# Scan over 64 blocks: values, tanh, residual and its statistics at other places of the block

### What is the reference?

```python
def step(buf, q_i):                    # buf: the last 64 rows of values
    ki = concatenate([buf, zeros((B, 1, D))], axis=1)
    alpha = softmax(einsum('bwd,d->bw', q_i[:, None, :] * ki, w2_w) + w2_b[0], axis=1)
    v_i = einsum('bwd,bw->bd', ki, alpha)
    return concatenate([buf[:, 1:, :], v_i[:, None, :]], axis=1), v_i
_, vs = scan(step, feature[:, :64, :], qs)         # B=4, T=2048, D=256
v_local = concatenate([feature[:, :64, :], vs])
y = tanh(v_local) * feature + feature
x = layernorm(x + (layer_norm(y) * ln_g + ln_b))
...
x = layernorm(x + moe_ffn(x))          # 8 experts, top 2, hidden 1024
```

### Which lines change?

In the notes of the code, `k` is the sweep. TensorE: the values of block n-1, whose two halves stood behind the sweeps (one before the flag's matmul, one after the next block's first sweep), are done two blocks late, both halves behind the constants of sweep 2 of block n. ScalarE: tanh goes from behind sweep 1 to behind sweep 2. VectorE: the residual (`ln_y`) goes from sweep 2 to behind sweep 4 (the slot ahead of the fifth sweep), its statistics from there to the block's end, between the flag's copy and the copy of the next block's rows. GpSimd: `keep_x1` goes ahead of the inverse deviation of the residual.

```diff
@@ GpSimd, scan_block
+                if row(n, 3):
+                    keep_x1(n - 3)
                 if row(n, 2):
                     inv_std(0, n - 2)
-                if row(n, 3):
-                    keep_x1(n - 3)
@@ TensorE, sweeps
                     const_b(k, Asb[p])
+                    if k == 2:
+                        if not isinstance(n, int) or n > 2:
+                            hold(pe, "pe", th_done, n - 2)
+                        values(n - 2, p, 0)
+                        values(n - 2, p, 1)
                     if k == 3 and prep:
                         prep_shift(n)
@@ TensorE, scan_block
                 if prep:
                     next_old0_a(1 - p)
-                hold(pe, "pe", th_done, n - 1)
-                values(n - 1, 1 - p, 0)
                 pe.reg_mov(left, PAIRS)
                 if row(n, 4):
                     pe.wait_ge(lg_kept, n - 2)
                 next_start(n, p, prep, c)
-                values(n - 1, 1 - p, 1)
@@ TensorE, before the blocks
-            values(0, 0, 0)
-            values(0, 0, 1)
@@ TensorE, after the blocks
-                if row(n, 1):
-                    hold(pe, "pe", th_done, n - 1)
-                    values(n - 1, 1, 0)
-                    values(n - 1, 1, 1)
+                if row(n, 2):
+                    hold(pe, "pe", th_done, n - 2)
+                    values(n - 2, n % 2, 0)
+                    values(n - 2, n % 2, 1)
@@ ScalarE, scan_block
-                    if k == 1:
+                    if k == 2:
                         tanh(n - 2)
@@ VectorE
             def next_rows(n, p, prep, c):
-                flag_out(c)
                 if prep:
                     old1_rows(p, c + 1)
@@ VectorE, scan_block
-                    if k == 2:
-                        ln_y(n - 2)
                     if k == 3 and row(n, 3):
                         ln_stats(n - 3, 1, z)
                     if k == 4:
-                        ln_stats(n - 2, 0, y)
+                        ln_y(n - 2)
                 c = checks(v, n, extra)
                 compare(c, p)
                 v.reg_mov(left, PAIRS)
+                flag_out(c)
+                ln_stats(n - 2, 0, y)
                 next_rows(n, p, prep, c)
```

### What did one profiled run look like?

One profiled execution on the slowest core, in us unless ns is written; L12 is line 12 of the kernel. 1 busy time (PEld: TensorE's weight loads), 2 busy tenths in 40 slices (PEclk: granted clock), 3 DMA queues, 4 the chain that ended last, 5 costly groups with the idle time before them and its releaser, 6 DMA issues.

```text
span 2126.1 us, 38998 instructions
## 1 busy us (share of the span) xinstructions
PE 1765.4 (83%) x11511; PEld 1467.0 (69%) x11511; DVE 1058.8 (50%) x3179; ACT 641.2 (30%) x1515; POOL 724.2 (34%) x1170
## 2 busy tenths in 40 slices
PE   5699999999999999999387999999999999990000
PEld 4577787888888888888165888787878788880000
DVE  2234445444444444444596445555454544444665
ACT  2422233333333333333101444333344334430000
POOL 1112244334334444433206131323132331106876
PEclk9866777777777777777698999999999999995555
DMA  5500000000000000000001121212122121106444
GB/s 131 135 25 1 10 10 10 10 10 10 10 10 10 10 10 10 10 10 10 11 0 40 43 86 40 81 48 82 56 75 80 46 82 53 40 21 183 126 131 123
DMA packets 81657, 100.40 MB, mean 47 GB/s; under 512 B 16985, under 2 KB 71074, under 8 KB 81442
## 3 DMA queue, kind: packets, MB, share of 16 engines
q1 hardware_dynamic: 69282, 65.75, 9.9%
q0 software_dynamic: 12288, 33.57, 5.6%
HBM read 65.74 MB, written 33.56 MB: 47 GB/s over the span
## 4 chain that ended last, share of the span: by engine, by line
PE 76%; issue 8%; POOL 7%; DVE 5%; ACT 2%; DMA 1%; ACTq 0%; POOLq 0%; DVEq 0%; SPq 0%
PE bank L509 73%; POOL wbuf L487 5%; PE bank L578 2%; DVE h_low L1398 1%; ACT h_high L1056 1%; DVE w_low L1386 1%; PE bank L849 1%; ACT arena L911 1%; PE bank L675 0%; POOL rstd_out L500 0%; DVE dT_high L1376 0%; DVE dT_low L1379 0%; DMA bqcol<-in_L_attn_wq_b 0%; ACT Ein L959 0%; DVE dT L1309 0%
## 5 line engine op out<-in xcount | busy, mean ns | idle before, releaser
L509 PE MATMUL bank<-w_both,h_high 128*128 128x512 f32 x1024 | 368.8, 402 | 25.5 <-DVE h_low L1398 13.4
L1061 ACT ACTIVATE arena<-bank,b1T 128x512 f32<-128x512 f32 x256 | 176.6, 690 | 542.5 <-PE bank L509 542.4
L1398 DVE TENSOR_TENSOR h_low<-arena,h_high 128x512 fp32r<-128x512 f32 x256 | 197.7, 784 | 233.8 <-ACT h_high L1056 233.6
L462 POOL DMA_INDIRECT stage<-x_rows,slot_token x128 | 138.0, 1078 | 511.7 <-PE bank L849 382.5
L509 PE MATMUL bank<-w_both,h_low 128*128 128x256 f32 x1024 | 288.8, 282 | 0.0
L509 PE MATMUL bank<-Asb,cst 128*128 128x97 f32 (+1 forms) x1164 | 258.3, 356 | 0.0
L509 PEld LDWEIGHTS bank<-w_both,h_high 128*128 128x128 f32 x1024 | 193.9, 189 | 74.8 <-DVE h_low L1398 18.1
L509 PEld LDWEIGHTS bank<-Asb,cst 128*128 128x128 f32 x1164 | 234.6, 275 | 0.4 <-issue 0.4
L509 PE MATMUL bank<-dT_high,w_high 128*128 128x512 f32 x512 | 200.9, 392 | 5.3 <-POOL w_both L455 3.4
L509 PE MATMUL bank<-dT_high,w_low 128*128 128x512 f32 x512 | 200.8, 392 | 0.0
L509 PE MATMUL bank<-dT_low,w_high 128*128 128x512 f32 x512 | 200.6, 392 | 0.0
(11 more groups left out here) (175 smaller groups left out, 2943.0 us busy)
## 6 DMA issues: line engine op xcount, KB each, us to landing
wbuf<-in_L_ffn_w SPq DMA_DIRECT2D x16, 1024.0 KB, 7.9
expert_out<-orow SPq DMA_DIRECT2D x32, 512.0 KB, 2.9
stage<-in_L_attn_feature SPq DMA_DIRECT2D x64, 128.0 KB, 2.5
x_rows<-xs SPq DMA_DIRECT2D x16, 512.0 KB
out<-stage SPq DMA_DIRECT2D x64, 128.0 KB, 2.7
xs<-x_rows SPq DMA_DIRECT2D x8, 512.0 KB, 8.9
stage<-x_rows,slot_token POOLq DMA_INDIRECT x128, 2.9
wbuf<-expert_out,slot_get POOLq DMA_INDIRECT x128, 3.0
```

Of the source, the lines that this page charges most:

```text
L462: pool.indirect_dma_start(stage[j % 2][:, t, :], None, x1d, bass.IndirectOffsetOnAxis(ap=slot_token[:, n:n + 1], axis=0), bounds_check=NT ...
L509: return pe.matmul(o, l, r, start=start, stop=stop, **kw)
L1061: act.activation(h_raw[:, m, :], ps_h[m % len(ps_h)][:], ACT.Relu, bias=b1T[:, bass.ds(e, 1), m:m + 1].rearrange("p o m -> p (o m)")).then ...
L1398: v.tensor_tensor(h_low[:, m, :], h_raw[:, m, :], h_high[:, m, :].bitcast(F32), ALU.subtract).then_inc(h_ready, 1)
```

### How long did it take before?

| what | value |
|---|---|
| time, median of 3 runs | 2134.09 us (2130.87 to 2135.55) |
| the profiled execution: its own time | 2127.96 us |
| the profiled execution: its span | 2126.1 us |
| TensorE busy, matmuls | 1765.4 us, 83% of the span |
| VectorE busy | 1058.8 us, 50% |
| ScalarE / GpSimd busy | 641.2 us / 724.2 us |
| 600 to 800 us (scan): TensorE busy | 196.82 us of 200 us |
| the same stretch: mean granted clock of TensorE | 0.75 |
| the same stretch: VectorE / ScalarE / GpSimd busy | 95.21 / 63.79 / 79.57 us |
| one scan block, from one fourth sweep to the next (600.33, 613.91, 627.82 us) | 13.6 to 13.9 us |
| the page's chain that ended last | TensorE 76% of the span |

### Faster or slower?

Run time went up by 2.2%.

| | before | after |
|---|---|---|
| time, median | 2132.48 us (2123.15 to 2135.55, 4 runs) | 2179.23 us (2159.21 to 2189.04, 4 runs) |
| ratio after / before | | 1.0215, 95% interval 1.0136 to 1.0294 |
| profiled execution: time / span | 2127.96 / 2126.1 us | 2159.21 / 2157.4 us |
| scan, from the first to the last first-row copy | 894.66 us | 921.09 us |
| the scan's mean granted clock | 0.742 | 0.721 |

What follows compares the result with a forecast made beforehand. The prediction took TensorE to bound the scan. Its terms, 0.6 - 0.2 + 0.1 - 0.1, summed to about 0.4 us a block, 24 us slower over 61 blocks, for a forecast of 2158 us, range 2128 to 2188.

Steps and rivals of the forecast that it cites:

- TensorE bounds the scan: Scan, 600 to 800 us: TensorE busy 196.82 of 200 us at mean clock 0.75, so most work can move, not hide.
- First half of the values: Before the flag's matmul, 0.42 us: removing it gains nothing, as the flag's weight load behind it still waits 0.20 us for VectorE.
- Second half: After the next block's first sweep, 0.65 us: without it row transposes fill most of the wait for X; gain about 0.4 us.
- Landing in the second sweep: Behind sweep two's constants, no wait to fill: both halves cost 1.2 us, or 0.6 us if about half comes back.
- The statistics ahead of the copy of R: VectorE at block's end: copy of R for the first sweep's weights slips about 0.25 us, partly hidden; 0.1 us in the sum.
- The residual moved out of the second sweep: Sweep two: the move relieves VectorE, but TensorE is behind there, so at most 0.1 us gained.
- TensorE's slow stretch in each block lasts as long as before: Condition on sweep two's landing cost: later work then runs faster sooner and about half of 1.2 us comes back.
- the sum of 0.4 us for each of 61 blocks: Whole block: 0.6 - 0.2 + 0.1 - 0.1 = about 0.4 us slower, 24 us over 61 blocks.
- The named way to the other side: Denser sweep brings TensorE's clock back earlier: 0.5 us won per block beyond costs, about 2103 us; chance of faster 0.18.

### Why the direction was right and the size was not

The main cause of the measured loss is the clock that TensorE is granted in the scan, and what most likely sets it off is that the values land in the second sweep. In the profiled executions the scan grew from 894.66 to 921.09 us and its mean granted clock fell from 0.742 to 0.721. A block, measured from one copy of the first rows of X to the next, is not longer at an unchanged mean clock of 0.75 (13.50 us after, 13.65 us on average before); the loss lies in blocks at 0.50 and 0.60, which take 18.74 and about 16.3 us; the kernel before has no full block at such a clock. With the move of the values and of tanh alone the kernel took 2182.84 us, all of the loss (the whole change: 2179.23 us; before: 2132 us). With the moves on VectorE and GpSimd alone it took 2129.67 us, ratio 0.9992 (0.9975 to 1.001). With the values left out of the blocks it took 2111.4 us, so the emptied place by itself is harmless; with the values at both places, and so 16 matmuls more in each block, 2263.28 us.

Point by point:

- The forecast was 2158 us (2128 to 2188): 0.4 us more for each of 61 blocks. The measured 2179.23 us lies in that range, but the loss came by another way, and that it fell there is in part luck.
- "TensorE bounds the scan", so most of its work can be moved but not hidden. As a count this does not hold in the traces: TensorE is shown busy 870.72 of 894.66 us, yet with 16 matmuls a block fewer the traced scan took 893.79 us. The block stayed at 13.65 us on average, and a part of what was saved shows as idle time (TensorE busy 13.03 instead of 13.42 us in a block of 13.53 and 13.48 us). The other executions of that kernel were 9 to 22 us quicker than the traced one, at a higher clock.
- First half of the values, gain nothing. Borne out: the flag's weight load waits for VectorE anyway, 0.20 us before and 0.30 us after.
- Second half, gain about 0.4 us. Borne out in the main: after the change TensorE waits 0.46 us for the first rows of X. From the first sweep's weights to those of the next sum it is 1.67 us instead of 1.97 us, both at half clock, a gain of 0.3 us.
- Landing in the second sweep, 1.2 us locally, 0.6 us in the sum. Borne out locally: 1.27 us at half clock, 0.63 us in a block where the clock rises just there.
- The statistics ahead of the copy of R, 0.1 us a block in the sum. Too much: with that part alone the weights wait 0.16 us longer for R, but the mean block is 13.65 us as before.
- The residual moved out of the second sweep, at most 0.1 us gained. Too little: with the moves of the values and of tanh alone an ordinary block takes 13.8 to 14.0 us, with the moves on VectorE as well 13.50 us.
- The step that failed is a condition within the cost of the landing place, that TensorE's slow stretch in each block lasts as long as before (then later work runs faster sooner and half of the cost comes back), and with it the sum of 0.4 us for each of 61 blocks. An ordinary block of the changed kernel takes 13.50 us, less than the mean of 13.65 us before. The loss lies in blocks that are not ordinary. Of the 26.4 us of the scan, 11.7 us arise in the first 13 intervals between copies, where three full blocks take 16.3 to 18.9 us at 0.50 to 0.60. Behind them it is 18.74 us at a clock of 0.50 followed by 16.28 us at 0.60, three times, and two single blocks of 16.33 us, against short ones of 11.35 to 12.99 us at 0.85 to 0.99. The forecast of +24 us came near the profiled execution (+26.4 us in the scan) by another way than it gave, and was half of the median (+46.7 us).
- The named way to the other side was that a denser sweep brings the clock back earlier in each block. It exists: the clock rises 4.5 to 5.0 us behind the copy in two blocks before (402.41 and 606.72 us) and 2.6 to 3.2 us behind it in ordinary blocks after, and single blocks at 0.94 to 0.99 appear, which the settled part of the scan before never has. But it falls earlier too, and slow blocks come with the quick ones.

That the clock falls and rises inside a repeated tile and that this is paid in every tile is described in the Trainium skill, TensorE: Matmul & The Clock Gate, section HAM oscillation — how this bites in real kernels, with waits for data as the reason. The alternation is in every trace here. The reason is not seen in them: in the block of 18.74 us at 0.50 the profile shows TensorE busy for 18.67 us.

How sure the parts are: that the clock carries the loss rests on blocks of equal work at three clocks (11.35, 13.50, 18.74 us) and on blocks that are no longer than before at the same clock. For the other three executions of the changed kernel only the lower clock of the whole span is known (0.795 to 0.798, against 0.82 before). That the landing place sets it off rests on three kernels (the moves of the values and of tanh alone, values left out, values at both places). The first moves tanh too, and the other two also change the amount of work, so that the place is the cause is likely and not shown apart from the length of the block. The values in a later sweep, or other work of the same length in the second one, were not tried, and why the clock does not rise in some of the blocks stays open.

### What carries over to other kernels?

Where the granted clock alternates inside a repeated block, compare whole blocks first, one window from mark to mark with its clock: a local gain or cost of a microsecond may not reach the block's length, and a harmless-looking move may lose the pattern. Then compare blocks at the same clock: there the price of added or moved work can be read. Length times clock, summed, is only a rough check: in the scan with half of the values done once more at their old place the sum was 664.7 us, against 663.7 us without, though at equal clock each block was 0.42 us longer. A TensorE shown busy 97% of a scan at a mean clock of 0.74 is no proof that removing work shortens the block.

### What did the runs show of the hardware?

The block and the clock can fall in step. In three kernels (before, with the moves on VectorE and GpSimd alone, with the values left out) the settled block lengths differ one by one (13.40 to 14.18, 13.54 to 13.84, 13.34 to 14.20 us) and average 13.65 us in all three in the traced executions. The low and high stretches of one block of the kernel with the values left out, marked from copy to copy:

```profile
401.72:406.73 5.01, 4.95 (x23) 4.46 (x22) 1.78 (x7) 1.66 (x6) 2.57 (x6) 0.50 0.00 0
406.73:413.55 6.82, 6.54 (x66) 5.24 (x65) 4.22 (x19) 2.44 (x8) 2.91 (x8) 1.00 0.00 0
413.55:415.05 1.50, 1.38 (x14) 1.21 (x6) 0.52 (x3) 0.25 (x1) 0.00 (x0) 0.50 0.00 0
```

In the changed kernel an ordinary block is 0.15 us shorter than that, and the clock's rise wanders through it by as much: 2.58 us behind the copy in one block, 3.19 us four blocks later. Those two rises are 54.61 us apart, four times 13.65 us. In the seventh block counted from the first the rise does not come at all:

```profile
514.70:517.28 2.58, 2.52 (x12) 2.21 (x11) 0.77 (x4) 1.02 (x4) 0.73 (x3) 0.50 0.00 0
517.28:524.11 6.83, 6.83 (x69) 5.69 (x68) 4.12 (x17) 2.91 (x9) 4.08 (x9) 1.00 0.00 0
...
568.70:571.89 3.19, 3.13 (x14) 2.68 (x12) 1.29 (x5) 1.02 (x4) 1.00 (x3) 0.50 0.00 0
571.89:578.71 6.82, 6.82 (x68) 5.74 (x68) 3.59 (x15) 2.91 (x9) 3.82 (x8) 1.00 0.00 0
...
595.70:614.50 18.80, 18.73 (x109) 15.28 (x107) 6.49 (x29) 4.46 (x16) 5.54 (x13) 0.50 0.00 0
```

With the moves of the values and of tanh alone the block is longer than 13.65 us (13.8 to 14.0 us), and every fourth one is slow. A kernel out of step also spreads more from execution to execution: 2225.72 to 2276.33 us with the values at both places, against 2124.05 to 2138.53 us for the kernel before in the same comparison. None of this was expected.
